# Second attention phase on 64x64 tiles, and first phase with contexts twelve tiles ahead and slots zeroed in sixteen pieces

## The chip, the cores and the metric

One NeuronCore of a Trainium2 (trn2) chip runs the whole program in one launch. The metric is the device time of one execution in microseconds (us), median of several executions. The profile is of one further execution. A core has TensorE (PE, with its weight loads listed as PEld), VectorE (DVE), ScalarE (ACT), GpSimd (POOL) and SyncE (SP, which here only issues DMAs). They run their own instruction streams and meet at semaphores.

## The reference, cut to what matters

Four layers, each an attention over a context of 64 rows per batch entry, then an expert layer. `x` is 64 batch entries of 64 tokens of 128 numbers, `ctx_2048` 64 x 64 x 256. The two phases that are edited are the attention of layers 0 and 1, with layer 0's mask:

```python
    x = x + _L0_xattn_ref(ctx_2048, _layernorm(x), mask_BxS2_fk1, mask_BxS2_fk1, ...)   # 8 heads of 16
    x = x + _L0_ffn_ref(_layernorm(x), ...)                                            # 8 experts, top 1
    x = x + _L1_xattn_ref(_layernorm(x), ctx_2048, L1_xattn_Wq, L1_xattn_Wkv, L1_xattn_null_kv, L1_xattn_Wout, ...)
    x = x + _L1_ffn_ref(_layernorm(x), ...)                                            # 8 experts, top 2, shared part
    ...
    def _L1_xattn_ref(x, context, Wq, Wkv, null_kv, Wout, ln_scale, ln_bias):          # HEADS, DH = 16, 64
        q = _split_heads(jnp.einsum('bnd,df->bnf', x, Wq))
        k, v = jnp.split(jnp.einsum('bmc,cf->bmf', context, Wkv), 2, axis=-1)
        k, v = (_split_heads(k), _split_heads(v))
        k = jnp.concatenate((nk, k), axis=-2)          # one null key and value ahead of the 64
        v = jnp.concatenate((nv, v), axis=-2)
        attn = jax.nn.softmax(jnp.einsum('bhid,bhjd->bhij', q * scale, k), axis=-1)
        out = jnp.einsum('bhij,bhjd->bhid', attn, v)
        out = jnp.einsum('bnf,fd->bnd', out.transpose(0, 2, 1, 3).reshape(b, -1, INNER), Wout)
        out = (out - mu) * jax.lax.rsqrt(var + EPS) * ln_scale + ln_bias
```

All is float32.

## The kernel before

The 4096 tokens are 32 tiles of 128 rows; a tile is two batch entries of 64 tokens. Eight phases follow one another: attention 0, experts 0, attention 1, and so on. Every phase writes its engines' streams by hand: a loop over tiles on each engine, in software pipelining (in one iteration an engine works for several tiles), and counted semaphores `done[...]` of `ATTENTION_SIGNALS` between them. `Link` orders dependent instructions on one engine.

Each attention phase also routes for the experts that follow (`Dispatch`): router logits on PE, ranks on DVE, and on POOL an indirect DMA that scatters each token's row into `slots`, a DRAM array of 8 regions (one an expert) of 4224 rows of 512 bytes. Slots that get no token must hold zeros. From the second layer on, an attention phase begins by fetching the experts' answers (`Arrivals`): POOL gathers rows (L497), DVE adds them and takes mean and variance (`arrive`, L513 to L519), POOL makes the reciprocal deviation (L525, L528).

**First attention phase, `l0_attention` (L1191).** SP issues the loads of tokens, the contexts of tiles 0 to 5 (`CTX_BUFS0` = 6 buffers), then per tile n, once n is projected and its projections read, the context of tile n+6; for n below 8 a clear of one region of `slots`, written from the SBUF tile `zeros` on 128 partitions (L1275); and two loads of later phases' weights. POOL waits for all eight clears in its step 12 (L1439), ahead of that step's scatters. PE per tile: turns probabilities (L1296) and scores (mask scores L1307, scores L1314, on tiles of 32 rows and 64 columns), turns the result and the normed tokens (L1326, L1329), projects (L1337 query, L1339 keys, L1343 values on 128x64 tiles), weighs V (L1352) and projects the output.

**Second attention phase, `l1_attention` (L1549).** 16 heads of 64, so a pair of heads fills 128 partitions; `PAIRS1` = 8. PE in iteration j: scores of tile j+1 (L1695), turns x of tile j+3 (L1646), turns the probabilities of tile j (L1711) in turn with the V projection of tile j+1 (L1685), turns the result of tile j-1 (L1723) in turn with the key projection of tile j+2 (L1672), half the query projection of tile j+2 (L1660), the output projection of tile j-1 (L1737) with a last instruction that adds a row through a tile of one row of ones (L1738), the other half of the query, and the PV product of tile j (`weigh_v`, L1753). Scores and PV product run on 128x64 tiles: keys and values of the two heads of a pair lie block-diagonal in `k_diag` and `v_diag`, the rest zeros:

```python
mm = mmul(s_ps[b * S:(b + 1) * S, p, c * P:(c + 1) * P],
          qt[:, p * HALF + c, b * S:(b + 1) * S], k_diag[:, p * HALF + c, b, :, :], start=True, stop=True)
```

DVE writes `k_diag` out of PSUM in four pieces (`k_out`, L1912). It also writes `v_sb` (L1921), and SP spreads it into `v_diag` with four DMAs per tile. A column of ones beside V gives the softmax sum out of the PV product. DVE per iteration j: softens tile j+1 (L1933 to L1938), `v_out` of j+1, `k_out` of j+2, statistics of j-1's output (L1963), norm, arrival, the update of j-1 (L1974 on), and last `scale_o` of tile j (L1950 to L1956). Before the loop DVE clears `v_diag`, `k_diag` and `v_sb` (L1999 to L2002), takes five arrivals and norms four tiles. The V projection of tile i waits for the scaling of an earlier tile, because both use the same PSUM banks.

Of the kernel before, what the change touches and what calls it, by code (L numbers as in the profile page):

```python
# [1158 lines left out]
def add_to_x(core, link, j, result, stats):  # L1159
# [10 lines left out]
    "PE": ("x_turned", "projected", "v_projected", "scored", "p_turned", "pv_done", "o_turned", "final",  # L1170
           "q_projected", "setup"),
    "ACT": ("xt_ready", "v_ready", "exped", "pt_ready", "ot_ready", "std", "qt_ready",
            "null_ready"),
    "DVE": ("lowest", "normed", "proj_read", "s_read", "shifted", "o_ready", "updated", "std_in", "rstd", "cleared",
            "soft_step", "o_step", "add_step", "k_ready", "y_stats", "y_step"),
    "Pool": ("pool_var", "y_rstd", "q_ready"),
# [8 lines left out]
CTX_BUFS0 = 6  # L1185
# [5 lines left out]
def l0_attention(core, io, loaded, to, arrived=None):  # L1191
# [9 lines left out]
    with ExitStack() as local:  # L1201
# [43 lines left out]
        def _(sp):  # L1245
# [11 lines left out]

            tokens_in(0)
# [4 lines left out]
            for i in range(1, CTX_BUFS0):  # L1263
                context_in(i)
            for g in range(2, GROUPS):
                tokens_in(g)
            for i in range(CTX_BUFS0, TILES):
                n = i - CTX_BUFS0
                sp.wait_ge(done["projected"], at["projected"] + n + 1)
                sp.wait_ge(done["proj_read"], at["proj_read"] + n + 1)  # L1270
                context_in(i)
                if n == 0:
                    sp.wait_ge(done["cleared"], at["cleared"] + 2)
# [4 lines left out]
                for dst, src, semaphore in core.later_loads[2 * n:2 * n + 2]:  # L1278
                    sp.dma_start(dst, src).then_inc(semaphore, 16)
                if n == NE:  # L1280
                    load_experts(core, sp, 1)
# [146 lines left out]
        def _(pool):  # L1428
# [17 lines left out]
        def _(dve):  # L1446
# [52 lines left out]
            link = Link(dve, core.setup_step, 0)  # L1499
# [29 lines left out]

    dispatch.ends_phase()  # L1530
# [13 lines left out]
OUT_PIECES = ((0, 3), (3, 3), (6, 2))  # L1544
L1_EPS = 1e-6
Y_STEPS = 2 + ADD_STEPS


def l1_attention(core, io, loaded, to, arrived=None):  # L1549
# [4 lines left out]

    nc = core.nc
    done, at = core.attention_signals.done, core.attention_signals.at()
    scale = float(HD1) ** -0.5  # L1560

    with ExitStack() as local:
        def sb(name, shape, dt=F32):
            return local.enter_context(nc.sbuf_tensor("l1a_" + name, shape, dt))

        ctx_sb = sb("ctx", [P, SLOTS, 2, P])
# [3 lines left out]
        k_diag = sb("k_diag", [P, PAIRS1, 2, 2, S])  # L1570
        v_sb = sb("v_sb", [P, 2, 2, PAIRS1, HD1 + 1])
        v_diag = sb("v_diag", [P, 2, 2, 2, PAIRS1, HD1 + 1])
        s_sb = sb("s_sb", [P, H1, S])
        probs = sb("probs", [P, H1, S])
        top = sb("top", [P, H1])
        null = sb("null", [P, 2, H1])
        pt = sb("pt", [P, PAIRS1, P])
        den = sb("den", [P, H1])
        inv = sb("inv", [P, H1])
        o_sb = sb("o_sb", [P, H1, HD1])  # L1580
        ot = sb("ot", [P, PAIRS1, P])
        ones = sb("ones", [1, P])
        row = sb("row", [1, D])
# [6 lines left out]
        act_ps = local.enter_context(nc.psum_tensor("l1a_act_ps", [P, 2, 512], F32))  # L1590
        dve_ps = local.enter_context(nc.psum_tensor("l1a_dve_ps", [P, 4, 512], F32))
        s_ps = local.enter_context(nc.psum_tensor("l1a_s_ps", [P, 2, 512], F32))
        loads_before = core.slot_loads
        v_in = core.v_in
        dispatch = Dispatch(core, *to, sb, 2, UNITS, dve_ps[:, 0, D:3 * D], dve_ps[:, 0, 3 * D:])
        arrivals = Arrivals(core, arrived, sb)

        def out_piece(i):  # L1600
            first, n = OUT_PIECES[i]
            view = dve_ps[:, i + 1, 0:n * 2 * (HD1 + 1)].rearrange("p (h d) -> p h d", d=HD1 + 1)
            return view, 2 * first, 2 * n
# [4 lines left out]
        def _(sp):  # L1608
            def load(i, slot):
                sp.wait_ge(done["v_projected"], at["v_projected"] + 2 * (i - 3))  # L1610
                sp.dma_start(ctx_sb[:, slot, :, :], core.dram["ctx_t"][:, bass.ds(i, 1), :, :]
                             .rearrange("p j h t -> p (j h) t")).then_inc(core.slot_in[slot], 16)

            def spread(i, buf):

                sp.wait_ge(done["v_ready"], at["v_ready"] + 2 * (i + 1))
                sp.wait_ge(done["pv_done"], at["pv_done"] + i - 1)
                for b in range(2):
                    for h in range(2):
                        sp.dma_start(v_diag[h * S:(h + 1) * S, buf, b, h, :, :],  # L1620
                                     v_sb[b * S:(b + 1) * S, buf, h, :, :]).then_inc(v_in[buf], 16)

            def step(j, slot, quad):
                if not is_tile(j, TILES - 1):
                    spread(j + 1, (slot + 1) % 2)
                if not is_tile(j, *range(TILES - SLOTS, TILES)):
                    load(j + SLOTS, slot)

            for i in range(SLOTS):
                load(i, i)  # L1630
            load_experts(core, sp, 3)
# [233 lines left out]
        def _(pool):  # L1865
# [1145 lines left out]
```

## Time and profile before

| | us |
|---|---|
| median of 3 executions | 1978.56 (1976.23 to 1978.62) |
| profiled execution, whole | 1979.72 |
| profiled execution, span of the core | 1977.5 |
| PE busy | 1538.5 (78% of the span) |
| DVE busy | 1124.5 (57%) |
| ACT busy | 706.8 (36%) |
| POOL busy | 603.4 (31%) |

Where an engine is busy is more telling than how much: the phases have different limits, so the rows below are of single stretches. The granted clock is the share of TensorE's full clock that it ran at; it has two levels, 1.2 and 2.4 GHz, and a mean in between is a mixture of both.

### The profile page before, as it was taken

How to read it: one execution, taken by the hardware profiler on the slowest of the kernel's cores; microseconds unless marked ns; L12 is line 12 of the kernel's file. 1: busy time of each engine (PE TensorE's matmuls, PEld its weight loads, DVE VectorE, ACT ScalarE, POOL GpSimd, SP SyncE). 2: the span in 40 equal slices, each digit the busy share in tenths (PEclk: the TensorE clock that was granted, in tenths of full speed). 3: DMA queues.
4: the chain of work that ended last, by engine and by line, in shares of the span. 5: the costliest groups of instructions: out<-in, count | busy, mean ns of one | idle time of the engine just before them, and what ended most of it. 6: DMA issues, size and time to landing. Idle time of an engine off the chain costs nothing. (4 is left out here: it accounts for less than half of the span.)

```text
span 1977.5 us, 43828 instructions
## 1 busy us (share of the span) xinstructions
PE 1538.5 (78%) x14584; PEld 1247.9 (63%) x14584; DVE 1124.5 (57%) x3337; ACT 706.8 (36%) x1971; POOL 603.4 (31%) x836
## 2 busy tenths in 40 slices
PE   6789488799999999998288885551888399998480
PEld 5578378588888878887155564451555277776470
DVE  5468542566666676675333366662333599996321
ACT  3345145132222222222022211640333288886140
POOL 2245400112222423413400074065000645743206
PEclk9779699899999999998599997665999699998695
DMA  8951111311111212211122113311221121110123
GB/s 253 290 172 34 35 42 43 115 46 40 38 45 50 61 32 55 58 39 39 41 66 63 49 52 61 132 57 52 63 62 51 50 80 36 51 31 16 46 69 89
DMA packets 167013, 133.76 MB, mean 68 GB/s; under 512 B 25872, under 2 KB 150672, under 8 KB 165520
## 3 DMA queue, kind: packets, MB, share of 16 engines
q1 hardware_dynamic: 152640, 105.14, 18.8%
q0 software_dynamic: 12288, 25.19, 4.4%
q8 instruction: 127, 2.08, 0.5%
q10 hardware_dynamic: 1872, 0.64, 0.1%
q14 instruction: 86, 0.70, 0.1%
HBM read 67.44 MB, written 46.42 MB: 58 GB/s over the span
## 5 line engine op out<-in xcount | busy, mean ns | idle before, releaser
L1672 PE MATMUL l1a_dve_ps<-l1a_ctx,s_l1a_w_k 128*128 128x128 f32 x1024 | 126.0, 277 | 0.0
L1685 PE MATMUL l1a_dve_ps<-s_l1a_w_v,l1a_ctx 128*128 128x512 f32 x256 | 121.5, 598 | 5.7 <-DVE l1a_o_sb L1956 5.7
L1672 PEld LDWEIGHTS l1a_dve_ps<-l1a_ctx,s_l1a_w_k 128*128 128x128 f32 x1024 | 121.1, 194 | 1.0 <-issue 1.0
L497 POOL DMA_INDIRECT l3a_y_back<-answers,back x64 | 64.2, 1003 | 183.3 <-DMA answers<-y_sb 167.2
L762 DVE COPY l1f_hid_t<-l1f_t_ps 128x256 f32<-128x256 f32 (+1 forms) x103 | 47.7, 463 | 126.6 <-PE l1f_t_ps L654 126.6
L1912 DVE TENSOR_SCALAR l1a_k_diag<-l1a_dve_ps,s_l1a_null_k 64x512 f32<-64x512 f32 x128 | 96.0, 750 | 37.9 <-PE l1a_dve_ps L1672 37.0
L829 POOL DMA_INDIRECT l1f_y_back<-answers,back x64 | 61.0, 954 | 184.0 <-DMA answers<-y_sb 164.8
L525 POOL TENSOR_SCALAR l1a_arrival_var<-mean_var 128x1 f32<-128x1 f32 x32 | 7.3, 228 | 329.6 <-DVE mean_var L519 329.6
L2611 ACT ACTIVATE l3a_probs<-l3a_s_ps,l3a_least 128x128 f32<-128x128 f32 x384 | 102.3, 406 | 1.9 <-DVE l3a_least L2683 1.9
L707 ACT ACTIVATE l1f_act<-l1f_h_ps 128x176 f32<-128x176 f32 (+1 forms) x103 | 37.3, 362 | 164.3 <-PE l1f_h_ps L648 95.8
L648 PE MATMUL l2f_h_ps<-w_in,l2f_xs_t 128*128 x142 | 81.0, 654 | 19.3 <-issue 16.0
L1830 ACT ACTIVATE l1a_qt<-l1a_act_ps 128x512 f32<-128x512 f32 x64 | 38.2, 597 | 145.9 <-PE l1a_act_ps L1660 145.9
L244 POOL DMA_INDIRECT slots<-l2d_route_rows,dest x64 | 61.4, 960 | 92.8 <-DVE dest L358 74.2
L2504 PEld LDWEIGHTS l3a_t_ps<-ident,l3a_probs 128*128 128x128 f32 x512 | 60.4, 149 | 36.9 <-issue 21.0
L762 DVE COPY l2f_hid_t<-l2f_t_ps 128x256 f32<-128x256 f32 x71 | 30.1, 424 | 93.7 <-PE l2f_t_ps L654 93.7
L2604 ACT ACTIVATE l3a_pt<-l3a_t_ps 128x512 f32<-128x512 f32 x128 | 71.2, 607 | 27.6 <-PE l3a_t_ps L2504 26.9
L2683 DVE TENSOR_REDUCE l3a_least<-l3a_s_ps 128x8 f32<-128x1024 f32 x64 | 74.7, 1210 | 9.4 <-PE l3a_s_ps L2517 9.3
L648 PE MATMUL l1f_h_ps<-w_in,l1f_xs_t 128*128 x142 | 61.7, 518 | 23.4 <-issue 21.6
L2504 PE MATMUL l3a_t_ps<-ident,l3a_probs 128*128 128x128 f32 x512 | 74.1, 290 | 6.2 <-DVE l3a_v_all L2699 5.3
L674 PE MATMUL l1f_y_ps<-w_out,l1f_hid_t 128*128 (+1 forms) x476 | 77.9, 293 | 0.1
L1825 ACT ACTIVATE l1a_ot<-l1a_act_ps 128x512 f32<-128x512 f32 x64 | 38.1, 597 | 102.5 <-PE l1a_act_ps L1723 102.5
L497 POOL DMA_INDIRECT l1a_y_back<-answers,back x32 | 34.0, 1062 | 125.4 <-POOLq L890 119.3
(484 smaller groups left out, 4209.6 us busy)
## 6 DMA issues: line engine op xcount, KB each, us to landing
slots<-zeros SPq DMA_DIRECT2D x8, 2112.0 KB, 10.4
l1a_v_diag<-l1a_v_sb SPq DMA_DIRECT2D x128, 130.0 KB, 2.4
xs<-slots SPq DMA_DIRECT2D x220, 64.0 KB, 1.8
answers<-y_sb SPq DMA_DIRECT2D x52, 256.0 KB, 2.3
l0a_ctx<-in_ctx_t SPq DMA_DIRECT2D x32, 128.0 KB, 2.9
l1a_ctx<-in_ctx_t SPq DMA_DIRECT2D x32, 128.0 KB
l2d_ctx<-in_ctx_tok SPq DMA_DIRECT2D x8, 512.0 KB, 3.7
l3a_v_all<-in_l3a_ctx_v SPq DMA_DIRECT2D x64, 36.0 KB
```

Source lines behind the costliest of these rows:

```text
L244: core.nc.gpsimd.indirect_dma_start(core.slots[:, :], bass.IndirectOffsetOnAxis(ap=core.dest[:, k, i:i + 1], axis=0), self.rows[:, b % ROW ...
L497: core.nc.gpsimd.indirect_dma_start(self.y_back[:, i % Y_BUFS, k, :], None, core.answers[0:self.cfg.tiles * P, :], bass.IndirectOffsetOnAx ...
L648: mmul(to, xs_t[:, s % 2, cols], io["w_in"][:, part], start=True, stop=True).then_inc(done["projected"], 1)
L674: mm = mmul(to, hid_t[:, i % HIDDEN, c * P:(c + 1) * P], w, start=(c == 0), stop=(c == n - 1))
L762: V.tensor_copy(hid_t[:, i % HIDDEN, 0:n], t_ps[:, i % 2, 0:n]).then_inc(done["hid_ready"], 1)
L1672: mm = mmul(dve_ps[:, 2 + p, c * P:(c + 1) * P], io["w_k"][:, half, col:col + P], ctx_sb[:, slot, half, :], start=(half == 0), stop=(half ...
L1685: mm = mmul(dve_ps[:, p, :], ctx_sb[:, slot, half, :], io["w_v"][:, half, p * 512:(p + 1) * 512], start=(half == 0), stop=(half == 1))
L1912: ins = V.tensor_scalar(k_diag[rows, p * HALF:(p + 1) * HALF, :, h, :], src, io["null_k"][rows, :], None, ALU.subtract)
L2504: mm = nc.tensor.transpose(t_ps[:, r % 2, h * P:(h + 1) * P], probs[:, r * BANK_HEADS + h, :], core.ident[:, :])
L2604: A.activation(pt[:, heads_of(r), :], t_ps[:, r % 2, :], ACT.Copy).then_inc(done["pt_ready"], 1)
L2611: ins = A.activation(probs[:, n, :], s_ps[:, r, h, :], ACT.Exp, scale=-1.0, bias=least[:, n:n + 1])
L2683: V.tensor_reduce(least[:, 8 * n:8 * n + 8], s_ps[:, banks, :, :].rearrange("p r h k -> p (r h) k"), AX, ALU.min).then_inc(done["lowest"], 1)
```

## The change

First phase:

- The contexts have twelve buffers (`CTX_BUFS0`), so SP runs twelve tiles ahead.
- `slots` is cleared in 16 pieces of half a region, each read from 64 partitions of `zeros`. The first is issued after the token loads, three more after the contexts of tiles 6 to 11, and then one per tile. POOL's wait in step 12 stays, now for 16 pieces.
- The loads of later weights come behind the clears; the router and biases of the first expert phase (four loads) move to ACT's queue.

Second phase:

- Scores and PV product run as 64x64 tiles: per pair, head and batch entry one matmul with half the moving columns; the head selects the row tile and its own PSUM bank, the batch entry the column tile. `k_diag`, `v_diag`, the spreading DMAs and their semaphores go.
- The V projection runs on 64-column tiles in pairs, one batch entry after the other.
- Keys leave PSUM on ACT, with the (negated) null key as bias. All turnings and the key and query projections share three PSUM banks in turn (`t_ps`), which ACT empties in the order in which PE fills them (`filled`, `emptied`).
- The softmax sums are a reduction of the probabilities on DVE (`sums`).
- The output projection begins with the added row as a full 128-row instruction (`top_row`) in place of the last one-row instruction. It follows the PV product.
- Before the loop there are two arrivals and one norm, and no large clears. The update of the tokens comes one iteration later on DVE, ahead of `sums` and `scale_o`.

```diff
-CTX_BUFS0 = 6
+CTX_BUFS0 = 12
+CLEARED_FIRST = 4
+CLEARED_PIECES = 2 * NE
...
+            def clear_slots(n):
+                rows = REGION // 2
+                sp.dma_start(core.slots[n * rows:(n + 1) * rows, :].rearrange("(p k) d -> p k d", p=P // 2),
+                             core.zeros[0:P // 2, :].unsqueeze(1).broadcast_to([P // 2, REGION // P, D]))\
+                    .then_inc(core.slots_cleared, 16)
...
+            sp.wait_ge(done["cleared"], at["cleared"] + 2)
+            clear_slots(0)
+            for i in range(6, CTX_BUFS0):
+                context_in(i)
+            for n in range(1, CLEARED_FIRST):
+                clear_slots(n)
+            for n in range(TILES):
+                i = n + CTX_BUFS0
...
-                if n < NE:
-                    sp.dma_start(core.slots[n * REGION:(n + 1) * REGION, :].rearrange("(p k) d -> p k d", p=P),
-                                 core.zeros[:, :].unsqueeze(1).broadcast_to([P, REGION // P, D]))\
-                        .then_inc(core.slots_cleared, 16)
...
+                if tile(i):
+                    context_in(i)
+                if n + CLEARED_FIRST < CLEARED_PIECES:
+                    clear_slots(n + CLEARED_FIRST)
+                else:
+                    first = 2 * (n + CLEARED_FIRST - CLEARED_PIECES)
+                    for dst, src, semaphore in core.later_loads[first:first + 2]:
+                        sp.dma_start(dst, src).then_inc(semaphore, 16)
...
                 if j == NE + 4:
-                    pool.wait_ge(core.slots_cleared, NE * 16)
+                    pool.wait_ge(core.slots_cleared, CLEARED_PIECES * 16)
...
+            def bank_free(*fill):
+                pe.wait_ge(done["emptied"], at["emptied"] + fill_no[fill] - TURNING_BANKS + 1)
...
+            def scores(i):
+                pe.wait_ge(*emptied("query", i, 1))
+                pe.wait_ge(done["shifted"], at["shifted"] + 2 * i)
+                for c in range(PAIRS1):
+                    for h in range(2):
+                        rows = slice(h * S, (h + 1) * S)
+                        for b in range(2):
+                            cols = slice(b * S, (b + 1) * S)
+                            mm = mmul(s_ps[cols, h, c, :], qt[rows, c, cols], kt[rows, c, cols], start=True, stop=True)
...
+            def project_v(i, b):
...
+                pe.wait_ge(done["o_ready"], at["o_ready"] + 2 * (i - 2) + b + 1)
...
+                for half in range(2):
+                    for h in range(2):
+                        mm = mmul(vo_ps[h * S:(h + 1) * S, b, :, :], ctx_sb[:, i % SLOTS, half, b * S:(b + 1) * S],
+                                  io["w_v"][:, half, h * 512:(h + 1) * 512], start=(half == 0), stop=(half == 1))
...
+                            mm = mmul(vo_ps[cols, h, c, :], pt[rows, c, cols], v_sb[rows, j % 2, b, c, :],
+                                      start=True, stop=True)
...
             def final(i):
-
-                pe.wait_ge(done["v_ready"], at["v_ready"] + 2 * up_to_last(i + 2) + 1)
-                if is_tile(i, TILES - 2, TILES - 1):
-                    pe.wait_ge(done["updated"], at["updated"] + i)
+                pe.wait_ge(done["add_step"], at["add_step"] + Y_STEPS * (i - 1) + 1)
                 dispatch.window_pe(pe, i)
...
+                mmul(y, core.top_row[:, :], row[:, :], start=True, stop=False)
...
-                mmul(y, ones[:, :], row[:, :], start=False, stop=True).then_inc(done["final"], 1)
...
+            for j in range(-3, TILES + 1):
+                if tile(j + 1):
+                    scores(j + 1)
+                if tile(j):
+                    turn_p(j, 0)
+                    turn_p(j, 1)
+                if tile(j + 1):
+                    project_v(j + 1, 0)
+                    project_v(j + 1, 1)
+                if tile(j - 1):
+                    turn_o(j - 1, 0)
+                    turn_o(j - 1, 1)
+                if tile(j + 2):
+                    project_k(j + 2, 0)
+                    project_k(j + 2, 1)
+                    project_q(j + 2, 0)
+                    project_q(j + 2, 1)
+                if tile(j):
+                    weigh_v(j)
+                if tile(j - 1):
+                    final(j - 1)
+                if tile(j + 3):
+                    turn_x(j + 3)
...
+            def sums(i):
...
+                link(V.tensor_reduce(den[:, :, :].rearrange("p h c -> p c h"), probs[:, :, :, :], AX, ALU.add))
+                V.tensor_tensor(den[:, :, :], den[:, :, :], null[:, :, :], ALU.add).then_inc(done["den_ready"], 1)
...
+            for j in range(-3, TILES + 2):
+                if tile(j - 2):
+                    y_statistics(j - 2)
+                if tile(j + 1):
+                    soften(j + 1)
+                if tile(j + AHEAD1):
+                    arrivals.arrive(dve, j + AHEAD1)
+                if tile(j + 1):
+                    v_out(j + 1, 0)
+                    v_out(j + 1, 1)
+                if tile(j - 2):
+                    update(j - 2)
+                if tile(j + 4):
+                    norm(j + 4)
+                if tile(j + 1):
+                    sums(j + 1)
+                if tile(j):
+                    scale_o(j)
...
-                queue = core.later_loads
+                queue = first_experts if phase == 1 else core.later_loads
...
-        core.constant_loads += shared_loads
+        core.constant_loads += shared_loads + first_experts
```

## Rows read from the trace of the kernel before

**Rows 1.** Stretches: busy PE, PEld, DVE, ACT, POOL; clock, DMA share, GB/s.

```profile
15.00:57.00 42.00, 38.91 (x677) 32.38 (x676) 30.87 (x115) 21.98 (x87) 12.72 (x27) 1.00 0.93 275
58.00:100.00 42.00, 26.20 (x357) 21.85 (x342) 17.62 (x67) 12.31 (x50) 8.85 (x18) 0.72 0.94 277
100.00:125.00 25.00, 17.98 (x202) 15.77 (x202) 10.21 (x42) 5.57 (x23) 3.85 (x9) 0.59 0.79 271
125.00:200.00 75.00, 70.65 (x1347) 60.69 (x1341) 63.28 (x246) 44.21 (x173) 47.06 (x73) 1.00 0.15 43
397.70:905.40 507.70, 501.99 (x4590) 426.43 (x4587) 350.92 (x915) 144.79 (x289) 140.16 (x226) 1.00 0.19 46
```

**Rows 2.** Timeline of PE: scores of two tiles. Start us, us, instructions [idle before].

```profile
397.67 1.92 PE L1695 MATMUL l1a_s_ps<-l1a_k_diag,l1a_qt 128*64 128x128 f32 x32
...
905.37 1.92 PE L1695 MATMUL l1a_s_ps<-l1a_k_diag,l1a_qt 128*64 128x128 f32 x32
```

**Rows 3.** Timeline of PE: parts of one tile of the second attention phase.

```profile
640.81 2.00 PE L1753 MATMUL l1a_dve_ps<-l1a_v_diag,l1a_pt 128*64 128x130 f32 x32
642.63 1.92 PE L1695 MATMUL l1a_s_ps<-l1a_k_diag,l1a_qt 128*64 128x128 f32 x32
644.48 0.33 PE L1646 MATMUL l1a_act_ps<-ident,l1a_xn 128*128 128x128 f32 x1
...
656.62 0.48 PE L1738 MATMUL l1a_dve_ps<-l1a_row,l1a_ones 1*128 1x128 f32 x2
657.04 1.16 PE L1660 MATMUL l1a_act_ps<-l1a_xt,s_l1a_w_q 128*128 128x128 f32 x8
```

**Rows 4.** Costliest groups: busy us, mean ns | idle before, releaser.

```profile
L1685 PE MATMUL l1a_dve_ps<-s_l1a_w_v,l1a_ctx 128*128 128x512 f32 x256 | 121.5, 598 | 5.7 <-DVE l1a_o_sb L1956 5.7
...
L1912 DVE TENSOR_SCALAR l1a_k_diag<-l1a_dve_ps,s_l1a_null_k 64x512 f32<-64x512 f32 x128 | 96.0, 750 | 37.9 <-PE l1a_dve_ps L1672 37.0
...
L2683 DVE TENSOR_REDUCE l3a_least<-l3a_s_ps 128x8 f32<-128x1024 f32 x64 | 74.7, 1210 | 9.4 <-PE l3a_s_ps L2517 9.3
```

**Rows 5.** Timeline of PE: parts of one tile of the first attention phase.

```profile
161.21 0.47 PE L1307 MATMUL l0a_s_ps<-s_l0a_mask_keys,ident 32*64 32x128 f32 x16
161.48 0.42 PE L1314 MATMUL l0a_s_ps<-l0a_keys,l0a_qt 32*64 32x128 f32 x16
161.97 0.33 PE L1326 MATMUL l0a_t_ps<-ident,l0a_o_sb 128*128 128x128 f32 x1
...
163.01 0.69 PE L1343 MATMUL l0a_p_ps<-s_l0a_w_v,l0a_ctx 128*64 128x64 f32 x16
163.52 0.61 PE L1352 MATMUL l0a_o_ps<-l0a_v_diag,l0a_pt 128*64 128x34 f32 x16
```

**Rows 6.** Timeline of POOL and PE: start and end of the second attention phase.

```profile
358.57 0.94 POOL L497 DMA_INDIRECT l1a_y_back<-answers,back  x1 [0.30 <-issue]
...
365.38 0.45 PE L1646 MATMUL l1a_act_ps<-ident,l1a_xn 128*128 128x128 f32 x1 [10.11 <-issue]
...
933.71 1.97 PE L1723 MATMUL l1a_act_ps<-ident,l1a_o_sb 128*128 128x128 f32 x8 [6.02 <-DVE l1a_o_sb L1956]
```

**Rows 7.** Timeline of PE: first projections of tiles 9, 10, 16 and 31.

```profile
54.02 0.39 PE L1337 MATMUL l0a_p_ps<-l0a_xt,s_l0a_w_q 128*128 128x128 f32 x2
...
66.89 0.77 PE L1337 MATMUL l0a_p_ps<-l0a_xt,s_l0a_w_q 128*128 128x128 f32 x2 [8.36 <-issue]
...
123.62 0.39 PE L1337 MATMUL l0a_p_ps<-l0a_xt,s_l0a_w_q 128*128 128x128 f32 x2
...
195.40 0.40 PE L1337 MATMUL l0a_p_ps<-l0a_xt,s_l0a_w_q 128*128 128x128 f32 x2
```

**Rows 8.** DMA, 0 to 210 us: rate in 40 slices; clears; the last issue.

```profile
GB/s 142 263 297 107 300 247 306 288 294 326 344 324 303 235 286 219 310 261 295 238 418 323 202 111 42 82 76 77 60 41 34 39 77 29 25 28 5 5 0 54
...
slots<-zeros SPq DMA_DIRECT2D x8, 2112.0 KB, 10.4
...
90.67 0.55 SPq L1275 DMA_DIRECT2D slots<-zeros  x1
```

More of the change, by code:

```diff
@@ L1262, in _ @@
             tokens_in(1)
-            for i in range(1, CTX_BUFS0):
+            for i in range(1, 6):
                 context_in(i)
@@ L1543, with turning_fills @@
 HALF = PAIRS1 // 2
-OUT_PIECES = ((0, 3), (3, 3), (6, 2))
 L1_EPS = 1e-6
 Y_STEPS = 2 + ADD_STEPS
+AHEAD1 = 5
+TURNING_BANKS = 3
+def turning_fills():
+    fills = []
+    for j in range(-3, TILES + 1):
+        fills += [("probs", j, 0), ("probs", j, 1), ("result", j - 1, 0), ("result", j - 1, 1),
+                  ("keys", j + 2, 0), ("keys", j + 2, 1), ("query", j + 2, 0), ("query", j + 2, 1), ("x", j + 3, 0)]
+    fills = [fill for fill in fills if 0 <= fill[1] < TILES]
+    return {fill: n for n, fill in enumerate(fills)}
 def l1_attention(core, io, loaded, to, arrived=None):
@@ new lines, in turn_o, with project_k @@
+            def turn_o(i, half):
+                pe.wait_ge(done["o_ready"], at["o_ready"] + 2 * i + 2)
+                bank_free("result", i, half)
+                for c in range(HALF):
+                    mm = nc.tensor.transpose(bank_of("result", i, half)[:, c * P:(c + 1) * P],
+                                             o_sb[:, half * HALF + c, :, :], core.ident[:, :])
+                mm.then_inc(done["filled"], 1)
+            def project_k(i, half):
+                pe.wait_ge(core.slot_in[i % SLOTS], (i // SLOTS + loads_before + 1) * 16)
+                bank_free("keys", i, half)
+                for c in range(HALF):
+                    col = (half * HALF + c) * P
+                    for part in range(2):
+                        mm = mmul(bank_of("keys", i, half)[:, c * P:(c + 1) * P], io["w_k"][:, part, col:col + P],
+                                  ctx_sb[:, i % SLOTS, part, :], start=(part == 0), stop=(part == 1))
+                mm.then_inc(done["filled"], 1)
@@ new lines, in ot_out, with kt_out @@
+            def ot_out(i, half):
+                act_eng.wait_ge(*filled("result", i, half))
+                act_eng.wait_ge(done["final"], at["final"] + i)
+                A.activation(ot[:, half_of(half), :], bank_of("result", i, half), ACT.Copy)\
+                    .then_inc(done["emptied"], 1)
+            def kt_out(i, half):
+                act_eng.wait_ge(*filled("keys", i, half))
+                act_eng.wait_ge(done["scored"], at["scored"] + i)
+                A.activation(kt[:, half_of(half), :], bank_of("keys", i, half), ACT.Identity, bias=io["null_k"])\
+                    .then_inc(done["emptied"], 1)
@@ L1854, in step @@
                     qt_out(j + 2, 0)
                     qt_out(j + 2, 1)
[L1857 to L1862 removed]
+                if tile(j + 3):
+                    xt_out(j + 3)
         @block.gpsimd
@@ L2783, in program @@
         core.slot_loads = 0
-        core.v_in = [ctx.enter_context(nc.semaphore(f"v_in_{b}")) for b in range(2)]
         core.plugs = nc.dram_tensor("plugs", (B, S), F32).ap()
```

528 lines of the change are left out of this document (188 added, 340 removed).

## The prediction, made before the changed kernel was run

> **What bounds the kernel now.** I read the busy time by stretches first, then the timeline of TensorE (PE) inside the two phases that are edited, then the groups of VectorE (DVE) and ScalarE (ACT) for what would come next, last the DMA rate. The span was 1977.5 us and the execution profiled with it took 1979.72 us, 1.2 above the median of 1978.56, so I add and take away from 1979.7.
>
> In the steady part of the second attention phase, from one tile's scores at 397.67 to those 29 tiles later at 905.37 [rows 2], a tile takes 507.7/29 = 17.51 us. PE is busy for 501.99 of the 507.7 us at a granted clock of 1.00, the upper level; DVE has 350.92 (12.1 per tile), ACT 144.79 (5.0), the DMA engines a share of 0.19 [rows 1]. The phase is bound by PE's own instruction stream. The 5.7 us that PE stood still are those ahead of the V projection, which waited for the scaled result on DVE [rows 4].
>
> The first attention phase is two phases. From 15 to 57 us PE is nearly always busy. From 58 to 125 us it has 26.20 of 42 and 17.98 of 25 us and the granted clock falls to 0.72 and 0.59, while the DMA share is 0.94 and 0.79 at 277 and 271 GB/s [rows 1]. Tile 9 begins its projections at 54.02, tile 10 only at 66.89 after 8.36 us of idleness, tile 16 at 123.62: 69.6 us for seven tiles. From there fifteen tiles take 71.8 us, 4.79 each, to 195.40 [rows 7]. The transfers in the way are eight clears of 2112 KB each, the last issued at 90.67; the contexts stand behind them on the same queue [rows 8].
>
> **The change, second attention phase.** PE's scores and PV product are each 32 instructions on 128x64 tiles (half of each operand is zero) and take 1.82 us (640.81 to 642.63) and 1.85 (to 644.48), 3.67 together, 57 ns per instruction [rows 3]. They become 64 instructions each on 64x64 tiles, which run four at a time, with half the moving columns. The trace has no 64x64 tile. From above: the first phase's V projection, sixteen instructions on 128x64 tiles of 64 columns, takes 0.51 us (163.01 to 163.52), 32 ns each. From below: its mask scores, sixteen on 32x64 tiles, take 0.27 (161.21 to 161.48), 17 ns each [rows 5]. The columns that pass per instruction, divided by the tiles that run together, are the same for 128 columns in eight 32x64 tiles and 64 columns in four 64x64 tiles (sixteen), so I take 18 ns: 64 x 0.018 = 1.15 us. Leaving the small tiles for full ones costs something: the next sixteen of the same kind take 0.49 us to the following full-size transposition against 0.27 [rows 5], so 0.22; the two stages now stand apart and each pays it. That makes 1.15 + 0.22 = 1.37, taken as 1.4 each, 2.8 for both.
>
> Before, entering the small tiles was paid once and is in neither 1.82 nor 1.85; I give 0.15 to 0.2 of it to the old pair too, so the two stages gain about 1.05. The V projection goes into pairs of 64-column tiles with the same streamed work and a mode change of its own, 0.13 to 0.25 more. The row of ones at the end of the output projection held PE from 656.62 to 657.04, 0.42 us, for a tile of one row [rows 3]; a full-size instruction pair takes its place, so 0.2 to 0.3 less. Net -1.1 us per tile. The V projection's stalls (5.7/29 = 0.2 per tile) should go, since the scaling no longer stands behind the update of the same step on DVE. With 30 tiles' worth of it: 30 x -1.3 = -39.
>
> Next in line is DVE. It loses the four key spreads of 750 ns (3.0 us) and gains one sum over 1024 elements, for which the nearest row is the 128x1024 reduction of the last phase, 1210 ns [rows 4]; 12.1 - 3.0 + 1.2 is about 10.3 us of a tile of some 16. ACT takes the keys in two further emptyings per tile, about 5.0 + 1.2 = 6.2. Three PSUM banks in turn mean that a fill waits for the emptying three fills earlier; with ACT idle for more than half the tile I price that at nothing, and at one emptying of about 0.6 us per tile (+18 in all) if the cover is gone. The 128 small transfers that spread V vanish; at a DMA share of 0.19 [rows 1] they were on no path: nothing, from either side.
>
> The start: today six gathers on POOL end at 359.5 (358.57 + 0.94), while DVE clears three tiles and takes five arrivals; PE's first transposition is at 365.38 [rows 6]. After it there are no large clears and two arrivals, so one rstd stands behind the last gather (two instructions on POOL, an estimate of 1.5 us), about 361: -4.5, between 0 and -6. The end: the last tile's result waits on DVE behind its routing, and PE stands for 6.02 us before 933.71 [rows 6]; scaling is now ahead of that: -3.5, between 0 and -6. The phase sums to -39 - 4.5 - 3.5 = -47.
>
> **The change, first attention phase.** Contexts run twelve tiles ahead and clears come in sixteen pieces of 1056 KB, one per tile from the opening on. PE no longer waits for a context: from 54.02 it goes on at 4.4 to 4.8 us per tile [rows 7]. What is left is the wait on POOL at its step 12 for all clears. Bytes ahead of the last clear: 17.3 MB of clears and about 8.4 MB else (tokens 2.1, contexts with their masks 25 x 0.19, weights 1.5); at 0.27 MB/us of [rows 1] the last lands at 95 to 99 us. POOL comes to the wait before that, behind tile 12's projections at 54 + 3 x 4.5 = 68; PE needs what POOL then does where it projects tile 13's output, some 8.5 tiles behind tile 9's projections, near 54 + 8.5 x 4.5 = 92. With a few us of routing behind the last clear (an estimate; the bounds below cover it) it starts again near 103: a stall of 11 us. The first tile behind a stall ran at the lower level (0.77 against 0.39 us for the same two instructions, 66.89 and 54.02 [rows 7]), so up to one more tile's length, 4 us. Tile 31 then projects at 54 + 22 x 4.6 + 11 + 4 = about 171 instead of 195.40: -24, between -8 (clears landing 16 us later) and -38 (wait and cold clock gone). Four weight loads move to ACT's queue ahead of its first work: 0 to 2 us of issuing, taken as 0, since PE doesn't start before its inputs land anyway. Loads of later weights come later on SP behind the clears; they are used after 200 us, with the DMA share at 0.15 from 125 on [rows 1]: 0.
>
> Sum: 1979.7 - 47 - 24 = 1908.7, say 1908.
>
> **Where a page speaks against it.** For the clears the trace shows 271 to 277 GB/s with a source on all 128 partitions [rows 1], and a slice of 5.25 us at 418 [rows 8]. The Trainium skill, "SBUF — State Buffer", section "Door 1: The DMA port swizzle (why [64,N] ≈ [32,N])", says that 64 neighbouring partitions reach only half of the DMA ports. The new clears read zeros from 64 partitions. No run here shows such a source. By that page's half of 435 GB/s, an estimate, they would go at no more than about 217; rival 2 works out what that would do here from rows.
>
> Of small instructions the trace has 17 ns each [rows 5]. The Trainium skill, "TensorEngine Tiling (Array Packing)", section "Instruction Overhead", gives a matmul some 60 cycles however few its columns, an estimate of 25 ns; 64 of them would be 1.6 us and the sum about 1933. The row of 17 ns stands against that rule, and the half way of rival 1 is its case here.
>
> **The rivals.** (1) Row tiles don't overlap: 64x64 costs what 128x64 of 64 columns does, 32 ns. Then a stage is 64 x 0.032 + 0.22 = 2.27, the two 1.8 longer than taken, a tile gains or loses 0.5 (-1.3 + 1.8 = +0.5), 30 x 0.5 = +15, and the sum is 1979.7 + 15 - 8 - 24 = 1963. Half way, at 24.5 ns, it is about 1935. For it: no row shows tiles of 64 rows. Against: eight tiles of 32 rows overlap. (2) The clears are slow because of their 64-partition source: half of the highest slice (418) is 209 GB/s [rows 8]; 17.3 MB take 83 us instead of 64, the last lands near 114, and tile 31 projects at about 185: -10 for the phase, 1922 in all. At half of the mean rate (135 GB/s) the phase would lose 35 and the sum be about 1967. (3) Slower: weight loads, one per instruction and now twice as many, aren't hidden and each 64x64 instruction costs 57 ns as today's do [rows 3]. A stage is 64 x 0.057 + 0.22 = 3.9, a tile 5.0 longer than taken, +3.7 net, 30 x 3.7 - 32 = +79: 2059. It turns the sign once a stage exceeds 2.58 us, that is (2.58 - 0.22)/64 = 37 ns. For it: weight loads are busy for 426.43 of the 507.7 us [rows 1]. Against: the 17 and 32 ns hold weight loads too.
>
> **How the numbers follow.** Forecast as summed (1885 to 1930, from the ends given for the L0 wait, the start, the end and the turning banks): 0.53. Rival 1: 0.10 in full, 0.08 half way. Rival 2: 0.20. Rival 3: 0.06. Better than 1885, with L0's wait gone: 0.03. The range goes from 1882 to 1962, which leaves out the better end, rival 3 and the far end of rival 2, some 0.1 together. A measurement can tell about 0.2% (4 us) from no change. Faster 0.92: all but rival 3 and a few in which rivals 1 and 2 meet; same 0.02; slower 0.06.
>
> **What would show it.** Scores and PV product each at about 1.4 us per tile (2.3 for rival 1, 3.9 for rival 3); the tile at 16.2 us with PE still over 97% busy; no stall ahead of the V projection; the phase's first transposition near 361; one stall of PE in the first phase, after 90 us, at a DMA rate near 270 (209 for rival 2); tile 31's projections near 171. It would be wrong if PE waited for a turning bank, for DVE's softening, or if the clears delayed contexts in spite of twelve buffers.

## The result

| | before | after |
|---|---|---|
| median | 1978.47 (1976.23 to 1978.62, 4 executions) | 1930.58 (1926.03 to 1934.29, 4 executions) |
| profiled span | 1977.5 | 1929.1 |

The ratio is 0.9759, with a 95% interval from 0.9737 to 0.9782: 47.9 us faster. The forecast was 1908 with a range from 1882 to 1962. The sign and the range hold, but the 22 us by which the time is above the forecast come from two misses against each other: the second attention phase gave 11 us more than the sum (58 against 47), and the first one, which was to give 24, took 7. A further 2.6 us lie behind both phases.

Where the time went can be read from a few starts on PE. First the second phase: its first instruction (L1745), the first transposition of tokens (L1739), the scores of tiles 0, 2 and 31 (L1662), and the first instruction of the next phase (L624). Columns are start, length, instructions, idle time before and what ended it.

```profile
358.75 3.50 PE L1745 MATMUL l1a_y_ps<-s_l1a_w_o,s_l1a_null_v 128*1 128x128 f32 x16 [3.40 <-PEq L890]
368.09 0.44 PE L1739 MATMUL l1a_t_ps<-ident,l1a_xn 128*128 128x128 f32 x1 [5.84 <-issue]
...
376.54 1.16 PE L1662 MATMUL l1a_s_ps<-l1a_kt,l1a_qt 64*64 64x64 f32 x64 [0.58 <-ACT l1a_qt L1808]
...
400.14 1.16 PE L1662 MATMUL l1a_s_ps<-l1a_kt,l1a_qt 64*64 64x64 f32 x64
...
858.56 1.16 PE L1662 MATMUL l1a_s_ps<-l1a_kt,l1a_qt 64*64 64x64 f32 x64
...
929.03 1.09 PE L624 MATMUL l1f_x_ps<-ident,xs 128*128 128x128 f32 x4 [26.60 <-PEq L1582]
```

From tile 2 to tile 31 it is 458.42 us, 15.81 per tile against 17.51 [rows 2]. In the trace of before the same six points of this phase lie at 351.69, 365.38 [rows 6], 373.07, 397.67, 905.37 [rows 2] and 980.03. So the phase begins 7.1 us later, and then wins 4.6 up to the scores of tile 2, 49.3 in the 29 tiles after it and 4.2 behind the last: 58.1. What follows the phase is 2.6 us longer (1000.1 against 997.5), which varies in the runs below from 994 to 1000 and follows none of the edits. 7.1 - 58.1 + 2.6 = -48.4, the difference of the spans.

Now the first phase and the steady part of the second as stretches (columns as in [rows 1]):

```profile
57.00:95.00 38.00, 37.33 (x714) 31.99 (x708) 32.09 (x127) 22.49 (x87) 12.45 (x25) 1.00 0.78 191
95.00:130.00 35.00, 0.20 (x8) 0.09 (x4) 0.00 (x0) 0.00 (x0) 0.00 (x0) 0.56 0.78 193
...
400.14:858.56 458.42, 458.42 (x6674) 368.12 (x6673) 296.18 (x736) 184.28 (x348) 132.38 (x216) 1.00 0.06 17
```

The contexts no longer stop PE: from 57 to 95 us it is busy for 37.33 of 38 at a clock of 1.00, where before it had 26.20 of 42 at 0.72 [rows 1]. But then all engines stand still for 35 us, and the DMA engines move 193 GB/s instead of 271 to 277. The timeline shows who waits for whom (POOL's wait in its step 12, PE's wait behind it, and tile 31's first projections):

```profile
130.60 0.23 POOL L525 TENSOR_SCALAR l0a_arrival_var<-mean_var 128x1 f32<-128x1 f32 x1 [44.59 <-DMA slots<-zeros]
...
134.46 0.66 PE L255 MATMUL l0a_y_ps<-ident,l0a_route_rows 128*128 128x128 f32 x2 [39.26 <-POOL l0a_route_rows L234]
...
202.12 0.40 PE L1348 MATMUL l0a_p_ps<-l0a_xt,s_l0a_w_q 128*128 128x128 f32 x2
```

Tile 31 projects at 202.12 instead of 195.40 [rows 7]. A chain of stalls (8.36 us [rows 7], then 4.67, 4.22 and 4.18 in the trace of before) has become one of 39.26, for the last clear.

In the second phase PE is now busy without a gap (458.42 of 458.42). One tile of it, the next tile's output projection, and some routing instructions of the tile before it:

```profile
601.17 1.16 PE L1721 MATMUL l1a_vo_ps<-l1a_v_sb,l1a_pt 64*64 64x64 f32 x64
602.26 0.61 PE L267 MATMUL l1a_y_ps<-s_l1f_w_router,shared_t 128*128 128x8 f32 x4
602.73 0.47 PE L1729 MATMUL l1a_y_ps<-l1a_row,top_row 128*128 128x128 f32 x2
603.04 1.95 PE L1733 MATMUL l1a_y_ps<-s_l1a_w_o,l1a_ot 128*128 128x128 f32 x16
604.82 0.27 PE L1739 MATMUL l1a_t_ps<-ident,l1a_xn 128*128 128x128 f32 x1
605.03 1.16 PE L1662 MATMUL l1a_s_ps<-l1a_kt,l1a_qt 64*64 64x64 f32 x64
606.12 1.09 PE L1669 MATMUL l1a_t_ps<-ident,l1a_probs 128*128 128x128 f32 x8
607.14 3.65 PE L1681 MATMUL l1a_vo_ps<-s_l1a_w_v,l1a_ctx 128*64 128x512 f32 x16
610.73 1.09 PE L1689 MATMUL l1a_t_ps<-ident,l1a_o_sb 128*128 128x128 f32 x8
611.65 3.74 PE L1699 MATMUL l1a_t_ps<-l1a_ctx,s_l1a_w_k 128*128 128x128 f32 x32
615.23 1.95 PE L1708 MATMUL l1a_t_ps<-l1a_xt,s_l1a_w_q 128*128 128x128 f32 x16
617.11 1.16 PE L1721 MATMUL l1a_vo_ps<-l1a_v_sb,l1a_pt 64*64 64x64 f32 x64
618.20 0.44 PE L255 MATMUL l1a_y_ps<-ident,l1a_route_rows 128*128 128x128 f32 x2
618.47 0.39 PE L1729 MATMUL l1a_y_ps<-l1a_row,top_row 128*128 128x128 f32 x2
618.70 1.95 PE L1733 MATMUL l1a_y_ps<-s_l1a_w_o,l1a_ot 128*128 128x128 f32 x16
...
586.65 0.39 PE L255 MATMUL l1a_y_ps<-ident,l1a_route_rows 128*128 128x128 f32 x2
586.88 0.39 PE L1729 MATMUL l1a_y_ps<-l1a_row,top_row 128*128 128x128 f32 x2
```

Scores and PV product take 1.09 us each from their start to the next instruction's (605.03 to 606.12, 601.17 to 602.26): 64 instructions of 17 ns. What the change back to full tiles costs would show in the stage behind, and is small there: the pair of L255 takes 0.27 us directly behind the PV product (618.20 to 618.47) and 0.23 two pairs later in another tile (586.65 to 586.88). The full-size row takes 0.31 us (602.73 to 603.04) or 0.23 (618.47 to 618.70), by what stands ahead of it, against 0.42 for the row of ones [rows 3].

### The profile page after: what moved, and what is told of

Same layout as the page of the kernel before. It is cut to its first block and busy times, and to the rows that moved or that the text cites. A ratio compares the mean times of both kernels' runs of the same rounds, so it can differ in the third digit from the quotient of the medians.

```text
span 1929.1 us, 48272 instructions
## 1 busy us (share of the span) xinstructions
PE 1479.6 (77%) x16888; PEld 1174.9 (61%) x16888; DVE 1057.4 (55%) x3143; ACT 751.0 (39%) x2035; POOL 604.2 (31%) x836
## 3 DMA queue, kind: packets, MB, share of 16 engines
q8 instruction: 145, 2.38, 0.5%
## 5 line engine op out<-in xcount | busy, mean ns | idle before, releaser
L1699 PE MATMUL l1a_t_ps<-l1a_ctx,s_l1a_w_k 128*128 128x128 f32 x1024 | 121.8, 278 | 0.0
L1699 PEld LDWEIGHTS l1a_t_ps<-l1a_ctx,s_l1a_w_k 128*128 128x128 f32 x1024 | 118.9, 195 | 1.6 <-issue 1.6
L1681 PE MATMUL l1a_vo_ps<-s_l1a_w_v,l1a_ctx 128*64 128x512 f32 x512 | 116.9, 598 | 0.0
L1908 DVE TENSOR_TENSOR l1a_o_sb<-l1a_vo_ps,l1a_inv 128x512 f32<-128x512 f32 x64 | 41.1, 684 | 90.0 <-PE l1a_vo_ps L1721 90.0
L1422 ACT ACTIVATE l0a_probs<-l0a_s_ps,l0a_least 128x64 f32<-128x64 f32 x256 | 56.0, 335 | 49.9 <-DVE l0a_least L1472 49.6
L1802 ACT ACTIVATE l1a_kt<-l1a_t_ps,s_l1a_null_k 128x512 f32<-128x512 f32 x64 | 44.1, 689 | 76.4 <-PE l1a_t_ps L1699 76.4
L1843 POOL TENSOR_SCALAR l1a_y_var<-l1a_y_mv 128x1 f32<-128x1 f32 x32 | 7.4, 230 | 203.2 <-DVE l1a_y_mv L1917 203.1
```

Source lines behind the costliest of these rows:

```text
L1681: mm = mmul(vo_ps[h * S:(h + 1) * S, b, :, :], ctx_sb[:, i % SLOTS, half, b * S:(b + 1) * S], io["w_v"][:, half, h * 512:(h + 1) * 512], s ...
L1699: mm = mmul(bank_of("keys", i, half)[:, c * P:(c + 1) * P], io["w_k"][:, part, col:col + P], ctx_sb[:, i % SLOTS, part, :], start=(part == ...
```

## Experiments

Two questions were open: what made the clears slow, and which parts of the second phase gave the gain. All times are medians; a ratio, where given, is to the kernel before on the same chip. "The changed kernel" below has 1930.58. The kernel before had 1979.36, 1980.25 and 1980.57 beside the runs below and 1978.47 beside the changed kernel, so a difference to the changed kernel is good to some 2 us.

**Clears from all partitions.** The pieces stay sixteen and in their places; only the source changes.

```diff
-                rows = REGION // 2
-                sp.dma_start(core.slots[n * rows:(n + 1) * rows, :].rearrange("(p k) d -> p k d", p=P // 2),
-                             core.zeros[0:P // 2, :].unsqueeze(1).broadcast_to([P // 2, REGION // P, D]))\
+                first, rows = n * 33 // 2, (n + 1) * 33 // 2 - n * 33 // 2
+                sp.dma_start(core.slots[first * P:(first + rows) * P, :].rearrange("(p k) d -> p k d", p=P),
+                             core.zeros[:, :].unsqueeze(1).broadcast_to([P, rows, D]))\
```

> The changed kernel with its sixteen clears read from all 128 partitions of zeros (16 or 17 rows each) instead of the first 64; nothing else. Theory 'source': the 64 neighbouring partitions are what holds the clears at 190 GB/s. Then the rate goes back to 265 to 285 GB/s, the last clear lands near 100 us instead of 130, POOL's wait of 44.6 us shrinks to about 15 and the time falls by 25 to 35 us to 1896 to 1906. Rival 'pieces': sixteen smaller transfers with contexts between them are slow by themselves. Then rate and time stay at 190 GB/s and 1930 (within 4).

Measured: 1895.39 us (1893.82 to 1896.03), ratio 0.9577 (0.9561 to 0.9593), 35 us below the changed kernel. The stretches from 20 us to 95, POOL's wait, PE's wait and tile 31:

```profile
20.00:57.00 37.00, 34.36 (x650) 28.51 (x648) 28.95 (x107) 21.56 (x85) 11.36 (x24) 1.00 0.93 271
57.00:95.00 38.00, 35.21 (x675) 29.88 (x672) 30.53 (x122) 21.14 (x80) 12.30 (x24) 1.00 0.98 279
...
95.96 0.23 POOL L525 TENSOR_SCALAR l0a_arrival_var<-mean_var 128x1 f32<-128x1 f32 x1 [12.23 <-DMA slots<-zeros]
...
99.82 0.66 PE L255 MATMUL l0a_y_ps<-ident,l0a_route_rows 128*128 128x128 f32 x2 [6.89 <-POOL l0a_route_rows L234]
...
165.97 0.39 PE L1348 MATMUL l0a_p_ps<-l0a_xt,s_l0a_w_q 128*128 128x128 f32 x2
```

Theory "source" holds: 271 to 279 GB/s, the last clear at 96 us, PE's stall 6.89 instead of 39.26. Sixteen pieces among the contexts go at the rate of the eight before (271 to 277 [rows 1]).

**Which 64 partitions.** Still 64, but from the middle.

```diff
-                             core.zeros[0:P // 2, :].unsqueeze(1).broadcast_to([P // 2, REGION // P, D]))\
+                             core.zeros[P // 4:3 * P // 4, :].unsqueeze(1).broadcast_to([P // 2, REGION // P, D]))\
```

> The changed kernel with the clears still read from 64 partitions, but from partitions 32 to 95 instead of 0 to 63. Theory 'which partitions': the first 64 lie on one half of the ways into SBUF, 32 to 95 on both halves; then the rate is that of 128 partitions (265 to 285 GB/s) and the time 1896 to 1906. Rival 'how many': 64 source partitions are slow wherever they lie; then 185 to 200 GB/s and 1930 (within 4).

Measured: 1894.20 us (1890.82 to 1898.26), ratio 0.9566 (0.9542 to 0.9590).

```profile
57.00:95.00 38.00, 34.79 (x653) 29.59 (x640) 29.81 (x119) 20.49 (x79) 12.36 (x24) 1.00 0.94 276
```

276 GB/s (259 from 20 to 57 us) from as many partitions as the changed kernel uses at 191 (182). It is not how many partitions are read but which.

**Half of them again.** Partitions 0 to 31, each with twice the rows.

```diff
-                sp.dma_start(core.slots[n * rows:(n + 1) * rows, :].rearrange("(p k) d -> p k d", p=P // 2),
-                             core.zeros[0:P // 2, :].unsqueeze(1).broadcast_to([P // 2, REGION // P, D]))\
+                sp.dma_start(core.slots[n * rows:(n + 1) * rows, :].rearrange("(p k) d -> p k d", p=P // 4),
+                             core.zeros[0:P // 4, :].unsqueeze(1).broadcast_to([P // 4, 2 * REGION // P, D]))\
```

> The changed kernel with the clears read from partitions 0 to 31 only, half of those it reads from. Theory 'which partitions': 0 to 31 lie on the same half of the ways into SBUF as 0 to 63, so the rate stays at 185 to 200 GB/s and the time near 1930. Rival 'how many': the rate goes with the number of partitions, about 95 GB/s; sixteen clears would take until 215 us or later and the time would be over 2000.

Measured: 1923.21 us, a single execution.

```profile
57.00:95.00 38.00, 36.56 (x692) 31.19 (x684) 33.36 (x132) 22.90 (x89) 13.11 (x26) 1.00 0.78 195
...
128.38 0.23 POOL L525 TENSOR_SCALAR l0a_arrival_var<-mean_var 128x1 f32<-128x1 f32 x1 [41.08 <-DMA slots<-zeros]
```

The rate of 0 to 63, with half the partitions. The Trainium skill, "SBUF — State Buffer", section "Door 1: The DMA port swizzle (why [64,N] ≈ [32,N])", has this as a table: 0 to 31 and 0 to 63 reach the same eight ports, 64 to 127 the other eight, and it gives 189 and 196 GB/s for 1 MiB from the first two. The three runs agree with it (195 for 0 to 31, 191 to 193 for 0 to 63, 276 for 32 to 95, which lie half on either side).

**The same in the kernel before.**

```diff
-                    sp.dma_start(core.slots[n * REGION:(n + 1) * REGION, :].rearrange("(p k) d -> p k d", p=P),
-                                 core.zeros[:, :].unsqueeze(1).broadcast_to([P, REGION // P, D]))\
+                    sp.dma_start(core.slots[n * REGION:(n + 1) * REGION, :].rearrange("(p k) d -> p k d", p=P // 2),
+                                 core.zeros[0:P // 2, :].unsqueeze(1).broadcast_to([P // 2, 2 * REGION // P, D]))\
```

> The kernel before with its eight clears read from partitions 0 to 63 instead of all 128. Theory 'source': the rate falls from 275 to about 190 GB/s, the contexts behind the clears come later, and the first attention phase grows by 25 to 40 us: 2003 to 2018. Rival 'pieces': unchanged at 1978.

Measured: 2014.00 us (two executions), ratio 1.0169 (1.0148 to 1.0189), 34 us slower.

```profile
20.00:57.00 37.00, 31.67 (x546) 26.20 (x545) 24.29 (x88) 18.14 (x72) 8.62 (x21) 0.91 0.78 183
...
228.68 0.40 PE L1337 MATMUL l0a_p_ps<-l0a_xt,s_l0a_w_q 128*128 128x128 f32 x2
```

Tile 31 of the first phase projects 33 us later than in [rows 7]. From 57 to 95 us, where weights and contexts come between the clears, the mean is 244 GB/s, so the rate of the clears shows best in the stretch above. The source alone does it, without any other part of the change.

**The second phase alone.** The changed kernel with the first phase's contexts and clears as before (six buffers, eight regions from 128 partitions, the four loads back on SP).

```diff
-CTX_BUFS0 = 12
+CTX_BUFS0 = 6
...
-                    pool.wait_ge(core.slots_cleared, CLEARED_PIECES * 16)
+                    pool.wait_ge(core.slots_cleared, NE * 16)
```

> The kernel before with the changed second attention phase alone: contexts six tiles ahead and eight clears of a whole region as before. By the two traces the first phase of the changed kernel is 7 us longer and its second phase 58 us shorter than before, so this should be 1978 - 58 = 1920, between 1916 and 1925. If the first phase's edits gave a gain that the traces hide, it would be above 1931.

Measured: 1923.18 us (1921.23 to 1925.15), ratio 0.9715 (0.9697 to 0.9733). Tile 31 of the first phase projects at 195.51, as in [rows 7], and from the scores of tile 2 to those of tile 31 it takes 458.46 us:

```profile
195.51 0.39 PE L1335 MATMUL l0a_p_ps<-l0a_xt,s_l0a_w_q 128*128 128x128 f32 x2
...
393.33 1.16 PE L1649 MATMUL l1a_s_ps<-l1a_kt,l1a_qt 64*64 64x64 f32 x64
...
851.79 1.16 PE L1649 MATMUL l1a_s_ps<-l1a_kt,l1a_qt 64*64 64x64 f32 x64
```

So the first phase's edits as made cost some 7 us (1930.58 - 1923.18 = 7.4), as tile 31's projections in the two traces say (202.12 - 195.51 = 6.6).

**One row tile at a time.** The same 64 instructions a stage, in another order; the PV product has the same edit.

```diff
-                for c in range(PAIRS1):
-                    for h in range(2):
-                        rows = slice(h * S, (h + 1) * S)
+                for h in range(2):
+                    rows = slice(h * S, (h + 1) * S)
+                    for c in range(PAIRS1):
                         for b in range(2):
```

> The changed kernel with the 64x64 matmuls of scores and PV product in another order: first all pairs for the upper row tile, then all for the lower one. Theory 'overlap': 17 ns per instruction comes of two row tiles and two column tiles at work together; with one row tile at a time only two are, and an instruction takes 32 ns as on 128x64 tiles: 2.05 us a stage instead of 1.09, 1.9 more per tile, 61 in all, about 1990. Rival 'instruction': 17 ns is the cost of an instruction; then the stages stay at 1.09 us and the time near 1930.

Measured: 1974.81 us, a single execution, 44 above the changed kernel.

```profile
605.96 1.91 PE L1662 MATMUL l1a_s_ps<-l1a_kt,l1a_qt 64*64 64x64 f32 x64
607.80 1.10 PE L1669 MATMUL l1a_t_ps<-ident,l1a_probs 128*128 128x128 f32 x8
```

1.84 us a stage, 29 ns an instruction, a little under the 32 expected. So 17 ns is not the cost of an instruction: it comes of alternating between the row tiles, and nearly as much as the whole gain of the change (47.9 us) hangs on this loop order. The sorted order also stays on one PSUM bank for 32 instructions and loads weights for the same row tile one after another; no run separates these from an overlap of the matmuls themselves. Without the alternation rival 1 of the prediction nearly comes about (1.84 us a stage against its 2.27).

**The row of ones.** First on the changed kernel, then on the faster base below.

```diff
-                mmul(y, core.top_row[:, :], row[:, :], start=True, stop=False)
+                mmul(y, core.top_row[0:1, :], row[0:1, :], start=True, stop=False)
```

> The changed kernel with the added row of the output projection through a tile of one row again, at its new place ahead of the projection. Theory: a tile of one row makes PE change its tiling, 0.1 to 0.2 us per tile, 3 to 6 us in all (1933 to 1937). Rival: the cost before came of its place at the end and not of its rows; then within 2 us of the changed kernel.

> That base with the added row of the output projection through a tile of one row. In the trace of the same edit on the changed kernel a tile of the second phase takes 16.13 us instead of 15.81, 0.32 more. Theory: this is real and 31 tiles make +8 to +11, about 1899. Rival: what the trace shows is made up for elsewhere, as the small difference of the times there (2 us) suggests; then within 3 us of the base.

Measured: 1932.74 us (1932.31 to 1936.33) on the changed kernel, only 2 above it, though a tile took 16.13 us in the trace instead of 15.81. In that trace the second phase is 10.4 us longer (580.7 against 570.3, from L1745 to L624), but it begins 3.7 us earlier and what follows it is 4.6 shorter, neither of which the edit touches; the changed kernel's own executions spread over 8 us (1926.03 to 1934.29). On the faster base, against that base on the same chip, it is 1900.63 (1897.14 to 1902.71) against 1888.56, 12 us more. The trace of the latter edit:

```profile
614.45 0.48 PE L1729 MATMUL l1a_y_ps<-l1a_row,top_row 1*128 1x128 f32 x2
614.86 2.05 PE L1733 MATMUL l1a_y_ps<-s_l1a_w_o,l1a_ot 128*128 128x128 f32 x16
```

It takes 0.41 us (614.45 to 614.86) where the changed kernel has 0.23 behind the same kind of step (618.47 to 618.70 there), and what follows it takes longer (2.05 instead of 1.95). With what comes ahead of it the tile is 0.32 longer, 10 us over the phase. Theory holds; the 12 us of the medians are a little above its range.

**Wide clears.** Zeros four times as wide, so a packet is 2 KB; 22 pieces of 12 rows a partition.

```diff
-        self.zeros = self.sb("zeros", [P, D])
+        self.zeros = self.sb("zeros", [P, 4 * D])
...
+                rows = 12 * P
+                sp.dma_start(core.slots[n * rows:(n + 1) * rows, :].rearrange("(p k w) d -> p k (w d)", p=P, w=4),
+                             core.zeros[:, :].unsqueeze(1).broadcast_to([P, 3, 4 * D]))\
...
-CLEARED_FIRST = 4
-CLEARED_PIECES = 2 * NE
+CLEARED_FIRST = 6
+CLEARED_PIECES = 22
```

> The changed kernel with zeros four times as wide, so that the clears go in packets of 2 KB instead of 512 bytes, from 128 partitions, in 22 pieces of 768 KB. If bytes set the rate, it is that of 128 partitions, 265 to 285 GB/s, and the time 1896 to 1906. If packets set part of it, the rate is above 300, the last clear lands before 90 us, ahead of PE's need near 92, and the time is 1885 to 1896.

> The changed kernel with wide zeros (2 KB packets from 128 partitions) once more, as the base for the two kernels beside it: 1889 (1885 to 1893).

Measured: 1889.55 us (1885.68 to 1892.23), ratio 0.9551 (0.9534 to 0.9567), and once more 1888.56 (1884.42 to 1890.36), ratio 0.9540 (0.9518 to 0.9562).

```profile
20.00:57.00 37.00, 33.06 (x624) 27.34 (x625) 28.00 (x103) 21.19 (x85) 11.45 (x25) 0.95 1.00 355
...
91.53 0.23 POOL L525 TENSOR_SCALAR l0a_arrival_var<-mean_var 128x1 f32<-128x1 f32 x1 [6.68 <-DMA slots<-zeros]
...
95.39 0.41 PE L255 MATMUL l0a_y_ps<-ident,l0a_route_rows 128*128 128x128 f32 x2 [1.34 <-POOL l0a_route_rows L234]
```

355 GB/s instead of 271, the last clear at 91.5 (a little behind the 90 expected), PE's stall 1.34 us. The pieces are also smaller and two more of them go ahead of the first tile, so packet size is not separated from these. From 57 to 95 us the rate is 227 GB/s at a DMA share of 0.65: one piece per tile no longer fills the engines. This is the fastest kernel of the study, 42 us under the changed one.

**Two turning banks**, on the wide base.

```diff
-TURNING_BANKS = 3
+TURNING_BANKS = 2
```

> That base with two turning PSUM banks instead of three in the second attention phase, so that a fill waits for the emptying two fills earlier. Theory: the first key projection then waits for the first half of the result to be emptied, about 0.8 us of ACT behind it with 0.46 of PE between: 0.3 to 0.6 us per tile, 10 to 19 us in all. Rival: ACT is idle enough that two do: within 3 us of the base.

Measured: 1915.98 us (1913.65 to 1918.48), 27 above its base; a tile takes 16.60 us (29 tiles in 481.41) instead of 15.81.

```profile
567.33 1.09 PE L1689 MATMUL l1a_t_ps<-ident,l1a_o_sb 128*128 128x128 f32 x8
568.76 3.81 PE L1699 MATMUL l1a_t_ps<-l1a_ctx,s_l1a_w_k 128*128 128x128 f32 x32 [0.34 <-ACT l1a_ot L1796]
572.41 2.16 PE L1708 MATMUL l1a_t_ps<-l1a_xt,s_l1a_w_q 128*128 128x128 f32 x16
574.50 1.16 PE L1721 MATMUL l1a_vo_ps<-l1a_v_sb,l1a_pt 64*64 64x64 f32 x64
```

The wait is where it was expected, ahead of the key projection for the emptied result. From start to start the result's turning takes 1.43 us (567.33 to 568.76) against 0.92 with three banks (610.73 to 611.65), the keys 3.65 against 3.58, the query 2.09 against 1.88: 0.51 + 0.07 + 0.21 = 0.79, the whole difference per tile, more than the 0.3 to 0.6 expected. In the traces of the two kernels the whole phase is 23.4 us longer (594.3 against 570.9); the rest of the 27 lies outside it.

## Why the prediction was right, and where it was off

That the time lies inside the range is in part luck: the second phase's surplus of 11 us hid a third of the 31 that the first phase fell short, and the range of 80 us was wide enough for either miss. The time is at the far end of what was called "as summed" (1885 to 1930).

*What bounds the second phase*: right. It was PE's instruction stream before and is so after, at 458.42 of 458.42 us, with DVE at 10.2 us per tile (296.18/29; 10.3 forecast) and ACT at 6.4 (6.2 forecast).

*Scores and PV product*: the mechanism was right, and the size too cautious. The value of 17 to 18 ns per instruction, taken from the 32x64 tiles [rows 5], was met at 17. The 0.22 for leaving small tiles was not: 1.09 us a stage instead of 1.4. In [rows 5] the next instruction after 32-row tiles comes 0.22 later; after 64-row tiles the pair behind takes some 0.05 longer (0.27 against 0.23, above). The pair went from 3.67 [rows 3] to 2.18, -1.49 instead of -1.05.

*The row of ones*: 0.32 per tile by experiment, forecast 0.2 to 0.3. *The stalls ahead of the V projection* [rows 4]: gone. *The tile*: -1.70 instead of -1.3. Against the gains stands the stretch of the turned probabilities and the V projection: 4.61 us (606.12 to 610.73) against 4.32 before (644.64 to 648.96), +0.29 where 0.13 to 0.25 was forecast. The output projection with its added row went from 2.38 (654.66 to 657.04) to 2.09 (602.73 to 604.82). So -1.49 - 0.2 for the stalls - 0.29 + 0.29 gives the -1.70, with shifts of about 0.1 and less, either way, left in the other stages. Before:

```profile
644.64 0.60 PE L1711 MATMUL l1a_act_ps<-ident,l1a_probs 128*128 128x128 f32 x4
...
648.96 0.60 PE L1723 MATMUL l1a_act_ps<-ident,l1a_o_sb 128*128 128x128 f32 x4
...
654.66 2.03 PE L1737 MATMUL l1a_dve_ps<-s_l1a_w_o,l1a_ot 128*128 128x128 f32 x16
```

*Start and end of the phase*: -4.6 and -4.2 against -4.5 and -3.5; the first transposition, forecast near 361, comes at 368.09, or 361.0 without the 7.1 by which the phase begins later. *Turning banks*: priced at nothing with three, and in the steady part none showed a wait; the price if the cover went (0.6 per tile, 18 in all) was below the 0.79 and 27 that two banks cost.

*The first phase*: here the step that failed is the rate of the clears. "At 0.27 MB/us of [rows 1] the last lands at 95 to 99 us" took the rate of a 128-partition source for a source of 64. With 128 partitions the step comes out: last clear 95.96, PE's stall 6.89 (forecast 11) and ended at 99.82 (103), tile 31 at 165.97 (171), 28 us under the 1923.18 of the second phase alone (24). One reading in it was off without harm: POOL came to the wait at 84 us there (95.96 - 12.23) and not at 68, still ahead of the last clear. With the source as written, 25.7 MB at 0.191 would land at 135 us; it landed at 130.6, POOL's wait grew to 44.59 us and PE's to 39.26.

*The rivals*: rival 2, held at 0.20, is what happened. Its size was off: it gave 209 GB/s, half of the highest slice, and slowed only the clears, for a last landing at 114 and -10 us. All traffic between the clears stands in the same queue and the whole stretch went at 191, so the phase lost 7. The page of the Trainium skill named beside it was right against the forecast; the runs with other partitions show that the choice of partitions is the cause. "64 neighbouring partitions" was too wide a wording, since 32 to 95 are neighbours too and went at 276. Rival 1 did not come, and the order of the loops is why. Rival 3 did not: twice as many weight loads, one with each instruction (6673 for 6674), are no bar to 17 ns.

## What to carry to other kernels

Before a transfer is cut into smaller pieces, look at which partitions each piece touches: here 64 partitions from 0 on moved no faster than 32 (191 and 195 GB/s), while 64 in the middle did as well as all 128 (276). Where small matmuls go to several row tiles, alternate between them in the order of issue; the same instructions sorted by row tile took 1.84 us instead of 1.09. And when a chain of stalls is removed, ask what the freed engine meets next: here the one wait for all clears.

## What the runs showed of the hardware

- From 57 to 95 us, a stretch mostly of 512-byte rows of zeros read from SBUF, the DMA engines moved 191 GB/s with partitions 0 to 63 as the source, 195 with 0 to 31, 276 with 32 to 95 and 279 with all 128. With 2 KB packets from all 128, in smaller pieces, it was 355 from 20 to 57 us, against 271 with 512 bytes.
- A 64x64 float32 instruction of 64 columns takes 17 ns when the order alternates between the two row tiles, and 29 ns when it goes through one row tile and then the other.
- The first full-size pair behind 64x64 tiles takes some 0.05 us longer than the same pair further on (0.27 against 0.23).
- A pair of instructions on a tile of one row between full-size ones made a tile of the kernel 0.32 us longer than a pair on 128 rows did (16.13 against 15.81), as much as the full-size pair itself takes (0.23 to 0.31).
